# Eight experts' first layer with 192 features contracted as 128 + 64, the 64-row parts of two feature blocks in two row tiles

## The chip, the core and the metric

One core of a Trainium2 chip runs the whole program. The metric is the device time of one execution in microseconds (us), as the median of several runs. All data is float32 but for a few small masks in bfloat16. TensorE (PE) multiplies, VectorE (DVE) and ScalarE (ACT) bring results out of PSUM, GpSimd (POOL) does small elementwise work and issues the indirect DMAs, and SyncE (SP) issues most of the others.

## What is computed

64 sequences of 144 tokens (16 image patches and 128 text tokens) of 192 features pass through two transformer layers. The part that the change touches is the mixture of experts in layer 0. The 9216 tokens are routed in 16 groups of 576 (4 sequences), each for itself, and an expert takes at most 180 tokens of a group:

```python
# per group of tokens: 4 sequences of 144 tokens = 576 tokens, D = 192, 8 experts, F = 768
probs = softmax(xg @ w_router); gate, idx = top_k(probs, 2)
expert_in  = einsum('gsec,gsd->egcd', dispatch, xg)        # [8 experts, g, 180, 192]
h          = relu(einsum('egcd,edf->egcf', expert_in, wi))  # wi [8, 192, 768]
expert_out = einsum('egcf,efd->egcd', h, wo)                # wo [8, 768, 192]
out        = einsum('gsec,egcd->gsd', combine, expert_out)
```

Everything else (patch embedding, the first attention with its mixing of heads, the second attention, the last attention with its feed-forward network and its low-rank part) is the same before and after.

## The kernel before

The program is written engine by engine, with semaphores between the engines. After the patch embedding a loop of 16 iterations (`GROUPS`) runs over groups of 4 sequences; each iteration takes a group through all the layers, one stage after another, and the next iteration starts when the last is done but for its stores. PSUM is used as four slots of two banks each. A list of units (`psum_units`) fixes by hand in which order TensorE fills the slots; `begin` waits until the slot's last reader has emptied it, `filled` and `emptied` are the waits of the readers and writers.

The experts' stage of a group goes like this:

- DVE computes which row of `expert_rows` (a table in HBM of 8 x 180 rows of 192 features) each token goes to. POOL scatters the tokens there with 12 indirect DMAs (L645). SP waits for them (L475) and loads the table back to `xe_tok`, 120 partitions x 12 rows, with three DMAs (L479), one for each third; each has its own semaphore `experts_in[i]`.
- TensorE turns each third (unit `("XT", i)`, L1380): 8 transposes, 4 blocks of rows by 2 halves of 96 features, into 96 partitions x 2 x 480 tokens. DVE (thirds 0 and 2, through the helper `copy`, L894) and ACT (third 1, L701) copy them to `xe`, [96, 2, 1440].
- `hidden(e, part)` (L1383 on) computes the first layer of expert e: for each of the six blocks of 128 hidden features two matmuls, one for each half of 96 input features, with 128 columns of `moe_wi` as weights and the expert's 180 tokens as the moving columns. Blocks 0 to 3 go to unit `("H", e, 0)`, two to a bank, and blocks 4 and 5 to one bank of unit `("H", e, 1)`. Every float32 matmul appears in the trace as two passes, each a weight load (PEld) and a matmul (PE), so an expert has 24 passes.
- ACT (L729) applies the relu to blocks 0 to 3, DVE (L1031) to blocks 4 and 5, into `hid`.
- `EO` (L1405) computes the second layer of the expert before, in two column tiles of 64 weights each (tokens 0 to 63 and 64 to 127 in two halves of the array, then the last 52 tokens by two halves of 96 output features), so 48 passes. DVE copies the result (L894) and SP stores it to `result_rows` with three DMAs (L486).
- The order on TensorE is H0, H1, EO0, H2, EO1, ... H7, EO6, EO7. When all the stores have landed, POOL gathers the result rows back with 12 indirect DMAs (L653) and DVE adds them to `h`; the next layer norm follows.

The weights of the experts are loaded once, ahead of the loop, by POOL: one DMA of `moe_wi` and one of `moe_wo` for each expert (L574, L575), and then some 27 DMAs of other weights. The loads of the first group's tokens by SP (L466 to L471) run at the same time, and POOL's next work is the first layer norm's `rsqrt` (L598).

In the second attention, `score_pair` (L1411 on) is a pair of row tiles already: the queries of one head lie in rows 0 to 63 and those of the next in rows 64 to 127, and the two heads' scores go to two banks. Its matmuls have 72 columns of weights and 144 moving columns (L1420), each followed by two small bfloat16 matmuls that mask the diagonal (L1424).

Of the kernel before, what the change touches and what calls it, by code (L numbers as in the profile page):

```python
# [26 lines left out]
ALU = mybir.AluOpType  # L27
# [101 lines left out]
W_MOE = 16 * (1 + 2 * EXPERTS)  # L129
# [5 lines left out]
def program(nc, a, out):  # L135

    with ExitStack() as ctx:
# [13 lines left out]
        moe_wi = sb("moe_wi", [HT, 2, EXPERTS, FF])  # L151
# [80 lines left out]
        xe_tok = view(R0, SLOT_P, SLOTS // SLOT_P, DIM)  # L232
        xe = view(R3, HT, 2, SLOTS)
# [180 lines left out]
        def _(sp):  # L414
# [58 lines left out]
            def experts(g):  # L473
# [4 lines left out]
                for i in range(3):  # L478
                    sp.dma_start(xe_tok[:, 4 * i:4 * i + 4], exp_v[:, 4 * i:4 * i + 4]).then_inc(experts_in[i], 16)  # L479
# [35 lines left out]
        def _(pool):  # L515
# [57 lines left out]
            for e in range(EXPERTS):  # L573
                pool.dma_start(moe_wi[:, :, e], a["moe_wi"][e]).then_inc(w_moe, 16)  # L574
                pool.dma_start(moe_wo[:, e], a["moe_wo"][e]).then_inc(w_moe, 16)  # L575
# [107 lines left out]
        def _(act):  # L683
# [14 lines left out]
            with act.Fori(0, GROUPS) as g:  # L698
# [27 lines left out]
                copy(("XT", 1), xe[:, :, 480:960], slot(("XT", 1))[0:HT, :, 0:480])  # L726
# [72 lines left out]
        def _(dve):  # L799
# [47 lines left out]
            with dve.Fori(0, GROUPS) as g:  # L847
# [178 lines left out]
                for i in (0, 2):  # L1026
                    copy(("XT", i), xe[:, :, 480 * i:480 * i + 480], slot(("XT", i))[0:HT, :, 0:480])
                for e in range(EXPERTS + 1):
                    if e < EXPERTS:
                        filled(dve, g, ("H", e, 1))  # L1030
                        nc.vector.tensor_scalar(hid[e % 2][:, 4:6].rearrange("p j n -> p (j n)"),  # L1031
                                                slot(("H", e, 1))[:, 0, 0:2 * CAP], 0.0, None, ALU.max)\
# [150 lines left out]
        def _(pe):  # L1183
# [17 lines left out]
            with pe.Fori(0, GROUPS) as g:  # L1201
# [173 lines left out]
                for i in range(3):  # L1375
                    pe.wait_ge(experts_in[i], g * 16 + 16)
                    s = begin(("XT", i))
                    for hf in range(2):
                        for c in range(4):
                            ins = nc.tensor.transpose(s[0:HT, hf, c * SLOT_P:(c + 1) * SLOT_P],  # L1380
                                                      xe_tok[:, 4 * i + c, hf * HT:(hf + 1) * HT], ident[0:SLOT_P, 0:SLOT_P])
                    ins.then_inc(psum_filled, 1)
                def hidden(e, part):  # L1383
                    s = begin(("H", e, part), [("XT", i) for i in range(((e + 1) * CAP - 1) // 480 + 1)])
                    for f in (range(0, 4) if part == 0 else range(4, 6)):
                        for hf in range(2):
                            ins = nc.tensor.matmul(s[:, (f % 4) // 2, (f % 2) * CAP:(f % 2 + 1) * CAP],  # L1387
                                                   moe_wi[:, hf, e, f * 128:(f + 1) * 128],
# [212 lines left out]
```

## Time and profile before

| | |
|---|---|
| time, median of 3 runs | 8006.39 us (7991.42 to 8029.5) |
| the profiled execution's own time | 8002.44 us |
| its span, first to last instruction | 8000.7 us |
| mean granted TensorE clock | 0.861 of 2.4 GHz |
| PE busy | 6503.6 us (81%), 66768 instructions |
| PE weight loads busy | 5618.4 us (70%) |
| DVE, ACT, POOL busy | 3676.2 (46%), 2536.5 (32%), 1630.3 us (20%) |
| DMA | 118089 packets, 117.27 MB, mean 15 GB/s |

The profiled execution's time is 1.7 us over its span. A busy engine in these numbers is one with some instruction in flight: the ends of matmuls are modelled and neighbours overlap, so a row's busy time divided by its count is nearer to what one matmul adds than its mean duration is. The chain that ended last tells which work could not be moved without moving the end; the timeline of one group tells how the stage is made up, as all 16 groups look alike.

### The profile page before, as it was taken

Reading aid. Unit: us, or ns where it says so; the run is one execution under the profiler, and the core shown is the slowest. Engines: PE = TensorE matmul, PEld = TensorE weight load, DVE = VectorE, ACT = ScalarE, POOL = GpSimd, SP = SyncE. Lnnn points to the kernel's source line nnn. Section 1 sums busy time; section 2 is a strip of 40 time slices with the busy share of each in tenths; the row PEclk is TensorE's granted clock in tenths of the full one; section 3 lists DMA queues with packets and bytes.
Section 4 is the critical chain, followed back from the end, with each engine's and each line's share of the span. In section 5 each row is a group of like instructions: output and inputs, shape, how many; then the busy total and the mean of one; then the engine's idle time right before and its main releaser. Section 6 shows DMA issues by size and latency. Waiting matters only on the chain.

```text
span 8000.7 us, 170002 instructions
## 1 busy us (share of the span) xinstructions
PE 6503.6 (81%) x66768; PEld 5618.4 (70%) x66768; DVE 3676.2 (46%) x8889; ACT 2536.5 (32%) x9008; POOL 1630.3 (20%) x1850
## 2 busy tenths in 40 slices
PE   6788887888878788887978878788787887878878
PEld 5677676776767777676767767777677676776767
DVE  3353553535535354353643536445354453544535
ACT  2142332324323242231423314234142341423414
POOL 3112121121212212122130221203112031121311
PEclk8788888888888898887988879889798897988979
DMA  4000000000000000000000000000000000000000
GB/s 110 21 8 15 7 9 21 8 17 5 9 21 8 20 3 10 20 8 21 2 13 16 8 21 2 18 11 8 21 1 19 11 9 21 1 20 9 9 21 4
DMA packets 118089, 117.27 MB, mean 15 GB/s; under 512 B 47292, under 2 KB 106530, under 8 KB 117132
## 3 DMA queue, kind: packets, MB, share of 16 engines
q1 hardware_dynamic: 99676, 61.22, 2.9%
q0 software_dynamic: 16016, 43.50, 2.0%
q8 instruction: 574, 9.40, 0.5%
q14 instruction: 287, 2.35, 0.1%
q10 hardware_dynamic: 1536, 0.79, 0.0%
HBM read 57.83 MB, written 40.82 MB: 12 GB/s over the span
## 4 chain that ended last, share of the span: by engine, by line
PE 47%; issue 35%; POOL 6%; DVE 6%; ACT 3%; DMA 2%; SPq 0%; DVEq 0%; POOLq 0%; ACTq 0%
PE ps L1236 7%; PE ps L1299 6%; PE ps L1387 6%; PE ps L1247 6%; PE ps L1324 5%; PE ps L1405 5%; PE ps L1271 4%; PE ps L1256 3%; POOL arena L653 2%; POOL expert_rows L645 2%; ACT arena L397 1%; PE ps L1216 1%; POOL rstd L598 1%; PE ps L1294 1%; PE ps L1380 1%
## 5 line engine op out<-in xcount | busy, mean ns | idle before, releaser
L701 ACT COPY arena<-ps 72x512 f32<-72x512 f32 (+4 forms) x720 | 389.8, 542 | 2347.4 <-PE ps L1216 1413.6
L894 DVE COPY arena<-ps 72x576 f32<-72x576 f32 (+6 forms) x832 | 496.2, 596 | 1076.6 <-PE ps L1380 328.1
L397 ACT ACTIVATE arena<-ps,negmax 108x144 f32<-108x144 f32 x2048 | 750.7, 381 | 591.6 <-DVE negmax L951 591.6
L1216 PE MATMUL ps<-ident,arena 96*96 96x96 f32 x1344 | 222.0, 328 | 765.8 <-DVE arena L879 636.3
L1216 PEld LDWEIGHTS ps<-ident,arena 96*96 96x96 f32 x1344 | 168.8, 169 | 830.4 <-DVE arena L879 513.8
L598 POOL TENSOR_TENSOR rstd<-var_eps,minus_half 96x3 f32<-96x3 f32 x192 | 168.9, 880 | 2820.3 <-DVE var_eps L872 2779.9
L405 ACT ACTIVATE arena<-ps,negmax 72x144 f32<-72x144 f32 x1536 | 559.2, 370 | 490.4 <-DVE negmax L1051 489.1
L620 POOL TENSOR_TENSOR arena<-arena,mix_in 96x432 f32<-96x432 f32 x512 | 568.1, 1133 | 526.1 <-PE ps L1299 292.7
L1271 PE MATMUL ps<-arena 72*32 72x72 f32 x18432 | 498.5, 241 | 78.7 <-DVE arena L894 34.6
L1299 PE MATMUL ps<-arena 97*108 97x144 f32 (+1 forms) x4096 | 543.8, 285 | 11.6 <-ACT arena L701 11.6
L1271 PEld LDWEIGHTS ps<-arena 72*32 72x32 f32 x18432 | 439.9, 119 | 137.9 <-issue 73.1
L951 DVE TENSOR_REDUCE negmax<-ps 108x4 f32<-108x576 f32 x512 | 384.4, 751 | 317.9 <-PE ps L1299 298.1
L1299 PEld LDWEIGHTS ps<-arena 97*108 97x108 f32 (+1 forms) x4096 | 511.2, 172 | 19.3 <-ACT arena L701 19.3
L1466 PE MATMUL ps<-arena,qkv_w 96*128 96x288 f32 x1536 | 486.6, 466 | 28.4 <-DVE arena L894 16.8
L1387 PE MATMUL ps<-arena,moe_wi 96*128 96x180 f32 x3072 | 502.4, 321 | 0.0
L1387 PEld LDWEIGHTS ps<-arena,moe_wi 96*128 96x128 f32 x3072 | 474.6, 192 | 11.3
L1324 PE MATMUL ps<-mix_out,arena 109*72 109x108 f32 x4096 | 454.3, 267 | 0.0
L1051 DVE TENSOR_REDUCE negmax<-ps 72x4 f32<-72x576 f32 x384 | 289.4, 754 | 333.9 <-PE ps L1424 322.1
L1324 PEld LDWEIGHTS ps<-mix_out,arena 109*72 109x72 f32 x4096 | 411.7, 149 | 18.4 <-issue 3.4
L397 ACT ACTIVATION_READ_ACCUMULATOR arena<-ps,negmax 108x1 f32 x2048 | 422.8, 206 | 0.0
L620 POOL TENSOR_TENSOR arena<-arena,own_head 96x216 f32<-96x216 f32 x512 | 285.1, 581 | 646.0 <-PE ps L1294 425.7
L1466 PEld LDWEIGHTS ps<-arena,qkv_w 96*128 96x128 f32 x1536 | 310.6, 213 | 142.4 <-issue 25.3
(224 smaller groups left out, 12129.5 us busy)
## 6 DMA issues: line engine op xcount, KB each, us to landing
arena<-expert_rows SPq DMA_DIRECT2D x48, 360.0 KB, 5.1
result_rows<-arena SPq DMA_DIRECT2D x128, 96.0 KB
h<-arena SPq DMA_DIRECT2D x16, 432.0 KB, 4.1
out<-h SPq DMA_DIRECT2D x16, 432.0 KB, 3.9
result_rows<-arena SPq DMA_DIRECT2D x256, 19.5 KB
moe_wi<-in_moe_wi POOLq DMA_DIRECT2D x8, 576.0 KB, 14.8
moe_wo<-in_moe_wo POOLq DMA_DIRECT2D x8, 576.0 KB, 16.4
arena<-in_x SPq DMA_DIRECT2D x32, 96.0 KB, 3.1
```

The lines of the kernel that those rows point to most:

```text
L397: ins = nc.scalar.activation(probs0[t % 3][0:RP, i, :], s[0:RP, i // 2, (i % 2) * TOK:(i % 2 + 1) * TOK], ACT.Exp, bias=negmax[t % 3][:, i ...
L405: ins = nc.scalar.activation(p12[s % 3][:, i // 2, i % 2, :], slot(("S1", s))[0:T72, i // 2, (i % 2) * TOK:(i % 2 + 1) * TOK], ACT.Exp, bi ...
L620: ins = nc.gpsimd.tensor_tensor(qg0[t % 3][0:HT, hf, 0:PN * n].rearrange("p (n g) -> p n g", g=n), q[:, hf, c0:c0 + PN].unsqueeze(2).to_br ...
L894: nc.vector.tensor_copy(out_, in_).then_inc(to_empty(key_), 1)
L1216: ins = nc.tensor.transpose(s[0:HT, hf, (j % HALF) * HT:(j % HALF + 1) * HT], src[:, j, hf * HT:(hf + 1) * HT], ident[0:HT, 0:HT])
L1236: ins = nc.tensor.matmul(s[0:m, c, 0:CH], w(hf), x[0:HT, hf, c * CH:(c + 1) * CH], start=(hf == 0), stop=(hf == 1))
L1247: ins = nc.tensor.matmul(o[:, j % HALF], x[0:k, f, j * HT:(j + 1) * HT], w[0:k, f, :], start=(f == 0), stop=(f == parts - 1))
L1271: ins = nc.tensor.matmul(s[32 * q:32 * q + 32, hf, e * n + at_col:e * n + at_col + T72], x(mh)[:, hf * HT + 32 * q:hf * HT + 32 * q + 32], ...
L1299: ins = nc.tensor.matmul(s[0:RP, i // 2, (i % 2) * TOK:(i % 2 + 1) * TOK], qg0[t % 3][0:r, hf, i * RP:(i + 1) * RP], k[0:r, hf, b * TOK:(b ...
L1324: ins = nc.tensor.matmul(o, p[:, i, mh * T72:(mh + 1) * T72], mix_out[:], start=True, stop=True)
L1387: ins = nc.tensor.matmul(s[:, (f % 4) // 2, (f % 2) * CAP:(f % 2 + 1) * CAP], moe_wi[:, hf, e, f * 128:(f + 1) * 128], xe[:, hf, e * CAP:( ...
L1466: ins = nc.tensor.matmul(s[0:128, c, 0:CH], qkv1_w[:, hf, 0 if name == "Q1" else 1, cols], fm_x[:, hf, c * CH:(c + 1) * CH], start=(hf == ...
```

## The change

The 192 input features are split as 128 + 64 rather than 96 + 96. For each block of 128 hidden features there is one matmul over features 0 to 127, on the whole array, and one over features 128 to 191, on 64 rows. The 64-row matmuls of blocks 0, 1 and 4 take array rows 0 to 63, those of blocks 2, 3 and 5 take rows 64 to 127; the blocks of one row tile lie in bank 0 of their unit and those of the other in bank 1. An expert still has 12 matmuls. For this the last 64 features of the tokens must lie in partitions 0 to 63 and again in 64 to 127: SP loads features 128 to 191 a second time, behind the 192 of each row (`xe_tok` has 256 columns now), with a DMA of its own for each third, and the second transpose of a block of rows turns columns 128 to 255. The weights of an expert come in with six DMAs in place of one.

```diff
-W_MOE = 16 * (1 + 2 * EXPERTS)
+W_MOE = 16 * (1 + 7 * EXPERTS)
...
-        moe_wi = sb("moe_wi", [HT, 2, EXPERTS, FF])
+        moe_wi_a = sb("moe_wi_a", [128, EXPERTS, FF])
+        moe_wi_b = sb("moe_wi_b", [128, EXPERTS, FT // 2, 128])
+        xe = sb("xe", [128, 2, SLOTS])
...
-        xe_tok = view(R0, SLOT_P, SLOTS // SLOT_P, DIM)
-        xe = view(R3, HT, 2, SLOTS)
+        xe_tok = view(R0, SLOT_P, SLOTS // SLOT_P, 256)
...
                 for i in range(3):
-                    sp.dma_start(xe_tok[:, 4 * i:4 * i + 4], exp_v[:, 4 * i:4 * i + 4]).then_inc(experts_in[i], 16)
+                    sp.dma_start(xe_tok[:, 4 * i:4 * i + 4, 0:DIM], exp_v[:, 4 * i:4 * i + 4]).then_inc(experts_in[i], 16)
+                    sp.dma_start(xe_tok[:, 4 * i:4 * i + 4, DIM:256], exp_v[:, 4 * i:4 * i + 4, 128:DIM]).then_inc(experts_in[i], 16)
...
-                pool.dma_start(moe_wi[:, :, e], a["moe_wi"][e]).then_inc(w_moe, 16)
+                pool.dma_start(moe_wi_a[0:HT, e], a["moe_wi"][e, :, 0]).then_inc(w_moe, 16)
+                pool.dma_start(moe_wi_a[HT:128, e], a["moe_wi"][e, 0:128 - HT, 1]).then_inc(w_moe, 16)
+                for r, cols, at, n in ((0, 0, 0, 2), (0, 4, 2, 1), (64, 2, 0, 2), (64, 5, 2, 1)):
+                    pool.dma_start(moe_wi_b[r:r + 64, e, at:at + n].rearrange("p a b -> p (a b)"),
+                                   a["moe_wi"][e, 128 - HT:HT, 1, cols * 128:(cols + n) * 128]).then_inc(w_moe, 16)
...
-                copy(("XT", 1), xe[:, :, 480:960], slot(("XT", 1))[0:HT, :, 0:480])
+                copy(("XT", 1), xe[:, :, 480:960], slot(("XT", 1))[:, :, 0:480])
...
-                        nc.vector.tensor_scalar(hid[e % 2][:, 4:6].rearrange("p j n -> p (j n)"),
-                                                slot(("H", e, 1))[:, 0, 0:2 * CAP], 0.0, None, ALU.max)\
+                        nc.vector.tensor_scalar(hid[e % 2][:, 4:6], slot(("H", e, 1))[:, :, 0:CAP], 0.0, None, ALU.max)\
...
-                    pe.wait_ge(experts_in[i], g * 16 + 16)
+                    pe.wait_ge(experts_in[i], g * 32 + 32)
...
-                    for hf in range(2):
-                        for c in range(4):
-                            ins = nc.tensor.transpose(s[0:HT, hf, c * SLOT_P:(c + 1) * SLOT_P],
-                                                      xe_tok[:, 4 * i + c, hf * HT:(hf + 1) * HT], ident[0:SLOT_P, 0:SLOT_P])
+                    for c in range(4):
+                        cols = slice(c * SLOT_P, (c + 1) * SLOT_P)
+                        nc.tensor.transpose(s[:, 0, cols], xe_tok[:, 4 * i + c, 0:128], ident[0:SLOT_P, 0:SLOT_P])
+                        ins = nc.tensor.transpose(s[:, 1, cols], xe_tok[:, 4 * i + c, 128:256], ident[0:SLOT_P, 0:SLOT_P])
...
-                def hidden(e, part):
-                    s = begin(("H", e, part), [("XT", i) for i in range(((e + 1) * CAP - 1) // 480 + 1)])
-                    for f in (range(0, 4) if part == 0 else range(4, 6)):
-                        for hf in range(2):
-                            ins = nc.tensor.matmul(s[:, (f % 4) // 2, (f % 2) * CAP:(f % 2 + 1) * CAP],
-                                                   moe_wi[:, hf, e, f * 128:(f + 1) * 128],
-                                                   xe[:, hf, e * CAP:(e + 1) * CAP], start=(hf == 0), stop=(hf == 1))
-                    ins.then_inc(psum_filled, 1)
+                def hidden(e):
+                    turned_ = [("XT", i) for i in range(((e + 1) * CAP - 1) // 480 + 1)]
+                    s = [begin(("H", e, 0), turned_)]
+                    place_of = ((0, 0, 0), (0, 0, 1), (0, 1, 0), (0, 1, 1), (1, 0, 0), (1, 1, 0))
+                    cols = slice(e * CAP, (e + 1) * CAP)
+                    for f, (part, bank, at) in enumerate(place_of):
+                        if f == 4:
+                            s.append(begin(("H", e, 1)))
+                        nc.tensor.matmul(s[part][:, bank, at * CAP:(at + 1) * CAP], moe_wi_a[:, e, f * 128:(f + 1) * 128],
+                                         xe[:, 0, cols], start=(at == 0), stop=False)
+                    for f in (0, 2, 1, 3, 4, 5):
+                        part, bank, at = place_of[f]
+                        r = 64 * bank
+                        ins = nc.tensor.matmul(s[part][:, bank, at * CAP:(at + 1) * CAP], moe_wi_b[r:r + 64, e, 2 * part + at],
+                                               xe[r:r + 64, 1, cols], start=False, stop=(f not in (0, 2)))
+                        if f in (3, 5):
+                            ins.then_inc(psum_filled, 1)
```

## Rows read from the trace of the kernel before

**Rows 1.** The page: busy engines, and the chain that ended last by engine and line

```profile
PE 6503.6 (81%) x66768; PEld 5618.4 (70%) x66768; DVE 3676.2 (46%) x8889; ACT 2536.5 (32%) x9008; POOL 1630.3 (20%) x1850
PE 47%; issue 35%; POOL 6%; DVE 6%; ACT 3%; DMA 2%; SPq 0%; DVEq 0%; POOLq 0%; ACTq 0%
```

**Rows 2.** The chain in the second group: start us, us, what

```profile
740.75 3.86 DMA arena<-expert_rows
744.65 5.09 PE ps L1380 x24
749.74 7.71 PE ps L1387 x48
757.45 3.09 PE ps L1405 x48
760.54 3.86 PE ps L1387 x24
764.40 3.09 PE ps L1405 x48
...
799.14 6.05 PE ps L1405 x96
805.22 0.47 DVE arena L894
...
806.53 1.41 DMA result_rows<-arena
```

**Rows 3.** Timeline of PE, one expert: start us, us, engine, line, operation, count

```profile
760.47 3.93 PE L1387 MATMUL ps<-arena,moe_wi 96*128 96x180 f32 x24
764.33 3.16 PE L1405 MATMUL ps<-moe_wo,arena 128*64 128x192 f32 x48
767.42 3.93 PE L1387 MATMUL ps<-arena,moe_wi 96*128 96x180 f32 x24
```

**Rows 4.** Timeline of the weight loads, and of PE at the change from EO to H

```profile
761.03 3.09 PEld L1387 LDWEIGHTS ps<-arena,moe_wi 96*128 96x128 f32 x20
...
760.47 0.19 PEld L1387 LDWEIGHTS ps<-arena,moe_wi 96*128 96x128 f32 x1
...
760.29 0.25 PE L1405 MATMUL ps<-moe_wo,arena 128*64 128x96 f32 x2
...
760.73 0.47 PE L1387 MATMUL ps<-arena,moe_wi 96*128 96x180 f32 x2
```

**Rows 5.** Timeline of PE and its weight loads at one `score_pair`, narrow windows

```profile
861.92 0.34 PE L1420 MATMUL ps<-arena 64*72 64x144 f32 x1
861.92 0.35 PE L1420 MATMUL ps<-arena 64*72 64x144 f32 x2
861.92 0.48 PE L1420 MATMUL ps<-arena 64*72 64x144 f32 x4
861.92 0.21 PEld L1420 LDWEIGHTS ps<-arena 64*72 64x72 f32 x4 [0.39 <-issue]
```

**Rows 6.** The same score pair: the pass before it, and its third pass

```profile
861.59 0.41 PE L1466 MATMUL ps<-arena,qkv_w 96*128 96x288 f32 x1
861.92 0.46 PE L1420 MATMUL ps<-arena 64*72 64x144 f32 x3
```

**Rows 7.** Busy time by stretch: engines, granted clock, DMA share, GB/s

```profile
745.00:749.00 4.00, 4.00 (x22) 3.78 (x21) 1.15 (x1) 0.82 (x1) 0.00 (x0) 0.50 0.42 93
749.50:753.60 4.10, 4.10 (x26) 4.10 (x25) 1.15 (x1) 0.77 (x1) 0.00 (x0) 0.89 0.02 4
743.50:746.50 3.00, 1.85 (x9) 1.63 (x10) 0.00 (x0) 0.00 (x0) 0.00 (x0) 0.50 1.03 228
38.00:48.00 10.00, 4.70 (x23) 4.17 (x22) 1.38 (x3) 0.00 (x0) 0.00 (x0) 0.79 0.77 149
```

**Rows 8.** Timeline: the router's weight loads, 96 columns each

```profile
715.58 3.92 PEld L1356 LDWEIGHTS ps<-router_w,arena 96*96 96x96 f32 x24
```

**Rows 9.** Timeline: the experts' units' readers, with idle time before, and H0

```profile
746.52 1.15 DVE L894 COPY arena<-ps 96x960 f32<-96x960 f32 x1 [18.31 <-PE ps L1380]
...
749.53 7.92 PE L1387 MATMUL ps<-arena,moe_wi 96*128 96x180 f32 x48
...
763.22 0.77 ACT L729 ACTIVATE arena<-ps 128x720 f32<-128x720 f32 x1 [6.18 <-PE ps L1387]
...
764.44 0.53 DVE L1031 TENSOR_SCALAR arena<-ps 128x360 f32<-128x360 f32 x1 [3.39 <-PE ps L1387]
```

**Rows 10.** SP's issues of the experts' rows, their landing, and the wait on them

```profile
740.75 1.39 SPq L479 DMA_DIRECT2D arena<-expert_rows  x3
DMA to landing us min/median/max: 3.8/5.1/6.3
...
746.30 3.03 PEld L1380 LDWEIGHTS ps<-ident,arena 120*96 120x96 f32 x16 [0.22 <-issue]
```

**Rows 11.** Timeline ahead of the loop, POOL and DVE

```profile
51.73 0.68 POOL L574 DMA_DIRECT2D moe_wi<-in_moe_wi  x1
...
74.57 0.52 POOL L587 DMA_DIRECT2D fc_b<-in_fc_b  x1
...
96.95 0.88 DVE L862 BATCH_NORM_STATS2 stats<-arena 96x6 f32<-96x192 f32 x3 [20.64 <-DMA arena<-in_txt]
...
98.78 0.88 POOL L598 TENSOR_TENSOR rstd<-var_eps,minus_half 96x3 f32<-96x3 f32 x1 [23.69 <-DVE var_eps L872]
```

More of the change, by code:

```diff
@@ L1026, in _ @@
                 for i in (0, 2):
-                    copy(("XT", i), xe[:, :, 480 * i:480 * i + 480], slot(("XT", i))[0:HT, :, 0:480])
+                    copy(("XT", i), xe[:, :, 480 * i:480 * i + 480], slot(("XT", i))[:, :, 0:480])
                 for e in range(EXPERTS + 1):
@@ L1392, in _ @@
                 for e in range(EXPERTS + 1):
                     if e < EXPERTS:
-                        hidden(e, 0)
-                        hidden(e, 1)
+                        hidden(e)
                     if e >= 1:
```

## The prediction

> **What bounds the kernel now.** First the page [rows 1]: PE is busy 81% of the span and holds 47% of the chain that ended last; the other engines are busy 20 to 46%. "Issue" (35%) is mostly PE time too, in places where the chain stepped back along PE. That is an average, so next the chain of one group [rows 2]. In the experts' stage it runs through the load of `expert_rows` (3.86 us), the 24 passes of the transposes (5.09), then H and EO in turn without a gap until 805.22, and from there to the stores and gathers. Nothing else stands in it for 60 us: a microsecond taken from PE between 744.65 and 805.2 ends the stage a microsecond earlier, and what follows (last copy, store, gathers, layer norm) hangs on that end and moves with it. All groups look like this one, so what one gains counts 16 times. ACT and DVE, the readers of H, sat idle 6.18 and 3.39 us before a read of 0.77 and 0.53 us [rows 9]: they are no bound.
>
> **An expert now.** The period is 6.95 us, from 760.47 to 767.42 [rows 3]. Twenty weight loads of H take 3.09 us, the last itself 0.19, so a pass adds (3.09 - 0.19)/19 = 0.1526 us [rows 4], and 24 passes 3.66 us. Two EO in a row take 6.05, one 3.09 [rows 2]: EO is 2.96 us of streaming. The rest, 6.95 - 3.66 - 2.96 = 0.33 us, is the two changes between whole array and column tiles. The one into H can be read alone: the last EO passes (96 columns, so 0.081 us by the pitch) start at 760.29, H's second pass should start 0.081 + 0.153 later, at 760.53, and starts at 760.73 [rows 4]. A change into matmuls with 128 columns of weights costs 0.20 us, the one into 64-column weights the remaining 0.13.
>
> **Part 1, the passes.** The six 128-row matmuls are 12 passes of the same 180 columns and 128 weight columns; I take their pitch at 0.1526 too, since EO's passes use 128 rows and stream at the same pace per column (below): 1.83 us. The twelve 64-row passes are six slots of two if the two row tiles run at once. No H matmul does that yet, but `score_pair` does [rows 5]: a window of 5 ns at 861.92 holds one pass, a window to 861.97 two, so the second starts within 0.05 us of the first; the third starts by 862.11 [rows 6], and the fourth ends 0.02 us after it. So the four passes of 144 columns start within some 0.21 us; one after another at 0.122 us each (144/180 of the pitch) they would start over more than 0.36. The four weight loads lie within 0.21 us, so the loads of the two tiles ran at once too. The column pairs of EO stream at 2.96/(12 x 1.5) = 0.164 us for 192 columns, a full pair at the pitch of one. So a slot costs 0.1526 (six 0.92 us). Bounds: 0.1526 and 0.305 (no overlap). I take the low one, the nearest row being the same kind of instruction on the same tiles. An expert drops from 3.66 to 2.75 us: 0.915 x 8 = 7.32 us a group.
>
> **Part 2, the changes of tiling.** Each expert has one more change, whole array to row tiles; the change into EO starts from row tiles instead. H0 and H1 follow each other, so one change back is new too: 9 in a group. In `score_pair` the change from the whole array reads: the 288-column pass starts at 861.59 and adds 0.244, the next tile's second pass is due 0.122 after that, at 861.96, and starts by 862.11 [rows 6]: 0.15 us for 72 weight columns, between the 0.13 of 64 and the 0.20 of 128. I take 0.20: 9 x 0.20 = 1.80 us. Bounds 0.09 (only what doesn't grow with the weights) and 0.30.
>
> **Part 3, the second load of features 128 to 191.** SP issues six DMAs instead of three, 1.39/3 = 0.46 us each [rows 10]; the last issue is at some 743.3, before its engines are free, so the issue is hidden behind the transfers. The packets are not: in the stretch 743.5 to 746.5 the 16 engines are fully busy (share 1.03) at 228 GB/s, which in packets of 768 bytes is 1.03 x 16/297 = 55 ns each [rows 7]. The first third releases PE at 744.65, and the third third was waited for so little that the 16 later transposes ran in one piece, 0.22 us idle before them [rows 10]: the transposes already go at the pace of the load. The change adds 1440 packets of 256 bytes. The nearest row is the patches' load, 192-byte pieces from the same memory by the same queue: 0.77 x 16 x 192/149 = 15.9 ns [rows 7]. Between 15.9 at 192 and 55 at 768 bytes a straight line gives 20 ns: 1440 x 20/16 = 1.8 us later for the last third, all of it on the path, since TensorE takes the thirds in order and H0 stands behind them. Bounds 1.4 us (15.9 ns) and 5.0 us (55 ns). A page of the Trainium skill, DMA: Bandwidth & Descriptors (Specifications), asks for at least 512 B a transfer for line rate; if each 256-byte packet took what 512 bytes take on that line (38 ns), the term would be 3.4 us. The patches' 12 bytes per ns against 14 for 768 bytes speak for the small price.
>
> **Part 4, the transposes.** As many passes as before, now 128 columns of weights. At the half clock that holds here (0.50 [rows 7]) 24 loads of 96 columns take 3.92 us, some 0.16 each [rows 8], so 128 need 0.21 against today's 5.09/24, 0.20 without the tail. Only the last third's eight are not hidden by the load: 0.1 us. The copies keep their 960 elements per partition (1.15 us [rows 9]) and only grow in partitions; the relu of blocks 4 and 5 keeps its 360: nothing, and the idle times of rows 9 hide much more than either could add.
>
> **Part 5, clock and start.** In this group the clock rises early in H0 (0.89 granted in 749.5 to 753.6, 0.50 in 745 to 749 [rows 7]). H0 now begins 1.9 us later after transposes with short waits in them; it could find the clock up (gain 0.4 us) or still down through all of H0 (2.3 us more). I take nothing and keep both ends. Ahead of the loop POOL issues 40 more DMAs, at 0.53 us (74.57 + 0.52 - 51.73 over some 43) 21 us: it is done at about 96.3 instead of 75.1, and its next work is asked for at 98.78 [rows 11]; 2.5 us of cover. At 0.66 us each it would be 2.7 us late. The first tokens' load, which holds DVE until 96.95, shares the DMA engines with these weights and may end a few us earlier or later. Once in the run: nothing, bounds -5 and +5.
>
> **Sum.** 7.32 - 1.80 - 1.8 - 0.1 = 3.6 us a group, x 16 = 58 us. The profiled execution took 8002.4 us (its span plus 1.7), 4 under the median of the three runs. 8002 - 58 = 7944; by the median 7948. I say 7946.
>
> **Rivals.** *Weight loads in turn.* If the two tiles' loads of 128 columns share one way in, a slot takes two loads, 2 x 0.105 (rows 8 by 128/96 and half the time at full clock) = 0.21 us: 8 x 6 x 0.06 = 2.8 us a group back, 0.8 left: 7992. Against it the loads of rows 5. Chance 0.08. *A tile's load waits for its own matmul.* Then a slot is 0.105 + 0.153 = 0.258 us, an expert's H 3.38, a group gains 8 x 0.28 - 3.7 = -1.5 us: 8028. In `score_pair` the first tile's second pass comes at most 0.19 us after its first [rows 6]; with both loads (72 columns, 0.06 us) in the open it would be 0.24. The rule stands in the Trainium skill, TensorE: Matmul & The Clock Gate (Part 3, what overlaps): loads overlap running matmuls only for other row groups. By that rule H would not hold 0.1526 today, where every pass and load has the same rows. Chance 0.03. *Dear packets.* 5.0 us for the second load leave 0.4 us: 7998. Chance 0.09. *The row tiles don't overlap* in these accumulating, 128-column passes: nothing is gained and the changes and the load are paid, 3.7 us a group, +59: 8061, slower. It decides from a slot of 0.23 us upwards, where 8 x (1.83 - 6s) = 3.7. Rows 5 speak against it; for it only that nothing here shows 128 columns on 64 rows. Chance 0.09. *More than forecast:* cheaper changes (0.09), 1.4 us for the load and the clock up give 5.3 us a group, 7918.
>
> **Chances.** Forecast, 7918 to 7970 with its bounds: 0.71. Range: the two middling rivals are taken in, the two dearest (0.12) are not: 7918 to 8000. A measurement can tell about 0.5%, 40 us, from no change. Faster by more (under 7966): 0.68, the forecast less a little for a mix of small prices. Slower by more (over 8046): 0.09. Same: 0.23.
>
> **What would show it.** H of one expert 3.14 us to EO's start instead of 3.86, the 12 later passes in pairs that start within some 0.05 us, a period of 6.24 us; H0 starting 10.7 us after SP's first issue of `expert_rows` instead of 8.8 (749.53 - 740.75 [rows 9, 10]), and EO7 ending 3.6 us sooner after that issue. Wrong if the pairs start 0.15 us apart, if the last third lands over 3 us later, or if H0 stays at half clock.

## The result and the profile after

The changed kernel takes 7895.59 us (median of 4 runs, 7877.53 to 7925.78) against 8005.92 us (7991.42 to 8029.5) before: ratio 0.9863, 95% interval 0.9823 to 0.9903. The forecast was faster, 7946 us. The gain is 110 us where 58 were predicted, and the time lies below the range of 7918 to 8000. So the sign held, and so did the overlap of the row tiles behind it. The size did not: the second load of the tokens was priced too high, and a part of the gain that the prediction has no term for lies outside the experts' stage.

The page of the changed kernel, its rows for [rows 1]:

```profile
PE 6387.9 (81%) x66768; PEld 5471.6 (69%) x66768; DVE 3675.7 (47%) x8889; ACT 2536.5 (32%) x9008; POOL 1648.0 (21%) x1890
PE 46%; issue 35%; POOL 7%; DVE 6%; ACT 3%; DMA 2%; SPq 1%; DVEq 0%; POOLq 0%
```

The same 66768 passes, and PE is busy 116 us less. Its chain of waits in the second group (start us, us, what), which answers to [rows 2]:

```profile
731.05 4.90 DMA arena<-expert_rows
...
748.56 2.03 PE ps L1398 x12
750.59 1.11 PE ps L1403 x12
751.70 3.09 PE ps L1420 x48
...
790.26 1.41 DMA result_rows<-arena
```

H is now two pieces, 2.03 us of whole-array passes (L1398) and 1.11 us of row-tiled ones (L1403), together the forecast 3.14. (L1420 is EO here.) PE's timeline for one expert, and for a window of 10 ns at the start of the row-tiled passes, which answers to [rows 3, 5]:

```profile
748.49 2.10 PE L1398 MATMUL ps<-xe,moe_wi_a 128*128 128x180 f32 x12
750.52 1.19 PE L1403 MATMUL ps<-xe,moe_wi_b 64*128 64x180 f32 x12
751.63 3.16 PE L1420 MATMUL ps<-moe_wo,arena 128*64 128x192 f32 x48
754.72 2.10 PE L1398 MATMUL ps<-xe,moe_wi_a 128*128 128x180 f32 x12
...
750.52 0.42 PE L1403 MATMUL ps<-xe,moe_wi_b 64*128 64x180 f32 x2
```

The period is 754.72 - 748.49 = 6.23 us (forecast 6.24). Two passes start within 10 ns of each other, and six such slots at the forecast 0.1526 us each are 0.92 of the 1.11 us. The rival "row tiles don't overlap" is out, and with it the two on weight loads.

The load and the transposes in the second group (timeline of SP and PE; the last column is idle time before and its releaser), which answers to [rows 9, 10]. They are followed by the windows of the same stretch (stretch, us, busy time of PE, weight loads, DVE, ACT, POOL, granted clock, DMA share, GB/s):

```profile
729.61 0.34 SPq L480 DMA_DIRECT2D arena<-expert_rows  x1
...
732.32 1.00 SPq L481 DMA_DIRECT2D arena<-expert_rows  x1
...
734.00 0.46 PE L1385 MATMUL ps<-ident,arena 120*128 120x120 f32 x1 [18.15 <-DMA arena<-expert_rows]
...
736.06 0.46 PE L1385 MATMUL ps<-ident,arena 120*128 120x120 f32 x1 [0.20 <-DMA arena<-expert_rows]
...
737.84 0.18 PEld L1385 LDWEIGHTS ps<-ident,arena 120*128 120x128 f32 x1 [0.29 <-DMA arena<-expert_rows]
...
739.10 0.27 PE L1386 MATMUL ps<-ident,arena 120*128 120x120 f32 x1
739.21 2.00 PE L1398 MATMUL ps<-xe,moe_wi_a 128*128 128x180 f32 x12
```

```profile
734.00:738.50 4.50, 4.30 (x20) 3.64 (x21) 1.16 (x1) 0.54 (x1) 0.00 (x0) 0.50 0.72 160
738.60:742.00 3.40, 3.40 (x28) 3.19 (x28) 1.16 (x1) 0.32 (x1) 0.00 (x0) 0.96 0.02 5
```

Each third is now waited for, briefly, as forecast (0.20 and 0.29 us idle). But H0 starts 739.21 - 729.61 = 9.6 us after SP's first issue, not 10.7, and it finds the granted clock up: 0.96 over the last transposes and the start of H0, where [rows 7] had the rise within H0.

### Where the 114 us between the two profiled spans are

8000.7 us before, 7886.9 after. The two spans are cut at the first gather of each group and the first scatter of the next, which both kernels have in the same number and order (the scatters themselves, 219 us in all, take the same time in both):

| stretch | before | after | change | forecast |
|---|---|---|---|---|
| start to first scatter | 230.9 | 226.8 | -4.1 | 0 (-5 to +5) |
| experts' stage, last scatter issue to first gather, x16 | 1118.9 | 1036.3 | -82.6 | -58 |
| rest of the loop, first gather to next first scatter, x15 | 6151.9 | 6126.2 | -25.7 | 0, not considered |
| after the last gather | 280.0 | 278.8 | -1.2 | 0 |

In the stage, means of the 16 groups: from H0 to the last EO pass 55.31 us became 49.56, so -5.75 (forecast -5.52); from SP's first issue to H0 8.88 became 9.47, so +0.6 (forecast +1.9). That is the 5.2 us a group against 3.6. The rest of the loop has no changed instruction in it, yet takes 26 us less. Windows of PE over single groups of it (stretch, us, PE busy and passes, granted clock, DMA share, GB/s), with the sum of all 15 (the windows are rounded to 0.1 us). Before:

```profile
808.40:1219.40 411.00, 344.10 (x3552) 0.87 0.03 7
...
sum 6151.90, PE 5144.14; mean PE 342.94
```

After:

```profile
792.10:1202.10 410.00, 342.43 (x3552) 0.86 0.03 7
...
5178.20:5584.10 405.90, 339.04 (x3552) 0.88 0.03 7
...
sum 6125.90, PE 5117.79; mean PE 341.19
```

The passes are the same 3552 a group, and PE's busy time in them is 26 us less, the whole difference. What differs is how long TensorE is granted 0.50 (1.2 GHz): summed over the clock records of these 15 stretches, 1651.7 us before and 1587.3 after. A group's stretch takes 407.8 to 411.6 us before and 405.7 to 411.3 after, and six of the 15 in the changed kernel are shorter than any before.

### The profile page after: what moved, and what is told of

It is laid out like the page before. It is cut to its first block, busy times and chain, and to the rows that moved or that the text cites. A ratio compares the mean times of both kernels' runs of the same rounds, so it can differ in the third digit from the quotient of the medians.

```text
span 7886.9 us, 170010 instructions
## 1 busy us (share of the span) xinstructions
PE 6387.9 (81%) x66768; PEld 5471.6 (69%) x66768; DVE 3675.7 (47%) x8889; ACT 2536.5 (32%) x9008; POOL 1648.0 (21%) x1890
## 4 chain that ended last, share of the span: by engine, by line
PE 46%; issue 35%; POOL 7%; DVE 6%; ACT 3%; DMA 2%; SPq 1%; DVEq 0%; POOLq 0%
PE ps L1241 7%; PE ps L1304 6%; PE ps L1252 6%; PE ps L1329 6%; PE ps L1420 5%; PE ps L1276 4%; PE ps L1398 3%; PE ps L1261 3%; POOL arena L659 2%; POOL expert_rows L651 2%; PE ps L1403 2%; ACT arena L398 1%; PE ps L1221 1%; POOL rstd L604 1%; PE ps L1299 1%
## 5 line engine op out<-in xcount | busy, mean ns | idle before, releaser
L707 ACT COPY arena<-ps 72x576 f32<-72x576 f32 (+3 forms) x704 | 374.5, 532 | 1890.3 <-PE ps L1221 1409.2
L900 DVE COPY arena<-ps 128x144 f32<-128x144 f32 (+6 forms) x800 | 459.3, 574 | 741.5 <-PE ps L1420 326.2
L965 DVE TENSOR_TENSOR arena<-arena,rinv 108x576 f32<-108x576 f32 x512 | 398.4, 778 | 17.8
L1420 PE MATMUL ps<-moe_wo,arena 128*64 128x192 f32 (+1 forms) x6144 | 401.1, 288 | 0.0
```

The costliest lines, as they stand in the source:

```text
L900: nc.vector.tensor_copy(out_, in_).then_inc(to_empty(key_), 1)
L1420: ins = nc.tensor.matmul(s[64 * c:64 * c + 64, 0, to:to + width], hid[(e - 1) % 2][:, f, starts[c]:starts[c] + 64], moe_wo[:, e - 1, f, at ...
```

## The experiments

The expectations below name theories. In the first two, theory A says that this second part of the gain is luck: the clock falls and rises at other places in each execution. Theory B says that the change itself makes the rest of the loop faster. From the padded kernels on, theory A says something else: the same work meets more or less half-clock time depending on the length of the group's period, whatever made it longer or shorter. Theories S and R are about the start, where the first tokens land sooner. By S the tokens' packets share the DMA engines with rows of 18432 bytes of another weight in the kernel before, and the changed kernel issues these later. By R it is the smaller packets of the experts' own weights that let the tokens through. The runs, in one table (us; the ratio is to the kernel before on the same chip; "rest" and its half-clock time as above):

| run | median | ratio [95%] | span | stage | rest | half clock in rest | first scatter |
|---|---|---|---|---|---|---|---|
| before again | 8006.75 | 0.9994 [0.9985, 1.0003] | 8015.7 | 1118.1 | 6163 | 1687 | 235.6 |
| after again | 7882.25 | 0.9845 [0.9831, 0.9858] | 7880.5 | 1038.3 | 6118 | 1573 | 227.0 |
| one row tile | 7994.24 | 0.9988 [0.9978, 0.9997] | 7981.5 | 1149.8 | 6117 | 1575 | 223.5 |
| no second load | 7891.62 | 0.9858 [0.9843, 0.9873] | 7887.5 | 1029.0 | 6134 | 1622 | 227.1 |
| before + 1.97 us | 7986.27 | 0.9978 [0.9968, 0.9987] | 7972.9 | 1145.5 | 6108 | 1568 | 228.6 |
| after + 5.01 us | 7992.44 | 0.9984 [0.9975, 0.9994] | 7992.1 | 1119.0 | 6148 | 1656 | 225.8 |
| tiles in blocks | 7951.91 | 0.9935 [0.9919, 0.9952] | 7949.8 | 1094.4 | 6135 | 1617 | 223.2 |
| other weights first | 7892.29 (one) | - | 7890.5 | 1039.3 | 6125 | 1593 | 227.9 |
| copied rows | 7892.62 | 0.9880 [0.9863, 0.9896] | 7892.3 | 1027.9 | 6143 | 1630 | 223.9 |
| copied and late | 7903.85 | 0.9889 [0.9872, 0.9905] | 7906.0 | 1029.2 | 6144 | 1620 | 234.3 |
| after + 1.97 us | 7954.19 | 0.9955 [0.9941, 0.9970] | 7949.3 | 1070.6 | 6161 | 1672 | 226.4 |

**Both kernels again**, unchanged (no edit), for what repeats.

> The kernel before, unchanged, for its own spread. Outside the experts' stage the two profiled executions differ by 26 us in 15 groups (6151.9 against 6126.2 us from the first gather of a group to the first scatter of the next), and by 64 us in the time that TensorE had the half clock there (1651.7 against 1587.3). Theory A, the clock falls and rises at other places in each execution and the 26 us are one draw of that: another execution of this kernel can come out anywhere within some 6120 to 6160 us there, with about 0.37 us for each us of half clock. Theory B, the change itself makes the rest of the loop faster: this execution is at 6150 again, within 5 us. Experts' stage (last scatter to first gather, 16 groups) 1119 us again by both; ratio of the times 1.00 within 0.3%.

> The changed kernel, unchanged. Theory A: experts' stage 1036 us again; the rest of the loop anywhere within 6120 to 6160 us and on the same line against its half-clock time; over five rounds the ratio is that of the stage and the start alone plus half the rest's share at most, 0.987 to 0.989. Theory B: rest of the loop at 6126 within 5 us and a ratio of 0.986.

Windows over the rest of the loop as above, one group and the sum, for the changed kernel's second profile:

```profile
2738.00:3144.20 406.20, 339.17 (x3552) 0.88 0.03 7
...
sum 6117.70, PE 5109.84; mean PE 340.66
```

The changed kernel's ratio, 0.9845, came out lower than the 0.987 to 0.989 that luck would have given, with the same pattern in the profile: rest 45 us shorter than in the second profile of before (6163). So the extra gain is no luck of one execution, and that it would shrink on repetition was wrong. Theory B's figures missed a little too: 6163 where it had 6150, and 6118 where it had 6126, give or take 5. The two profiles of one kernel differ by 8 to 11 us in the rest.

**One row tile**: every 64-row part in the same row tile. The blocks of the second bank then use other blocks' weights, so the kernel computes something else with the same number and shapes of passes.

```diff
-                        r = 64 * bank
+                        r = 0
```

> The changed kernel, but all six 64-row matmuls of an expert use array rows 0 to 63 (the blocks of the second bank read the other blocks' weights, so the result is another). If the gain is the overlap of two row tiles, the 12 passes take 12 x 0.1526 = 1.83 us instead of 0.92: 0.92 us more for each expert, period 7.15 us, the stage 7.3 us longer in each group, 117 us in all, and the kernel 35 us slower than the one before. If loads of a row tile can't be hidden behind its own matmuls, a pass takes about 0.26 us: 2.2 us more for each expert, 280 us in all. If the gain came from the 128-row matmuls or from elsewhere, hardly a change.

The chain in the second group (start us, us, what):

```profile
749.97 2.02 PE ps L1403 x12
752.00 3.09 PE ps L1420 x48
755.09 2.03 PE ps L1398 x12
757.12 2.02 PE ps L1403 x12
```

The row-tiled piece takes 2.02 us instead of 1.11, and the median is 7994.24 - 7882.25 = 112 us above the changed kernel's, where 8 x 0.91 x 16 = 117. The stage is 7.0 us a group longer. So the overlap of the two row tiles is the cause of the stage's gain: without it the stage takes 1149.8 us, 31 more than before the change. The kernel as a whole is yet no slower than before, where 35 us more were expected (ratio 0.9988): its rest is 6117 us, 35 to 46 less than before, with no overlap in it, and the start and the end are shorter too. The shorter rest is the matter of the padded kernels below. The run shows besides that weight loads with the same rows as the running pass are hidden as well: 12 passes of 180 columns with 12 loads of 128 take 2.02 us, which is 12 times 0.1526 and 0.19 for the change of tiling.

**No second load**: what the load of features 128 to 191 into columns 192 to 255 costs. Rows 64 to 127 then hold what was there before, so this kernel leaves out a part of the tokens.

```diff
-                    sp.dma_start(xe_tok[:, 4 * i:4 * i + 4, DIM:256], exp_v[:, 4 * i:4 * i + 4, 128:DIM]).then_inc(experts_in[i], 16)
...
-                    pe.wait_ge(experts_in[i], g * 32 + 32)
+                    pe.wait_ge(experts_in[i], g * 16 + 16)
```

> The changed kernel without the second load of features 128 to 191 and without the wait for it; the rows 64 to 127 of the second half then hold what was there before, so that part of the result is another. My prediction had 1.8 us a group for this load, 29 us in all. The trace of the changed kernel says less: the third third's transposes begin 1.05 us later after SP's first issue than before, H0 0.6 us later, so 10 us in all (0.13%), the other 0.45 us being given back by a clock that is up for the last transposes. Stage 1026 us rather than 1036 if that is right, 1007 if the load cost what I had predicted.

The stage is 7 to 9 us shorter in all (0.45 to 0.6 a group), where 16 x 1.8 = 29 was forecast, and the measured time no better: the rest of the loop gave 8 to 16 us back. H0 starts 8.87 us after the first issue against 9.47, though the third third's transposes begin 0.8 us sooner (7.31 against 8.11): in 13 of the 16 groups they then run at half clock to their end, while with the load in place the clock is up before H0 in 12 of 16.

**Before with a pad**: the kernel before, with one operation on GpSimd between the last scattered result and the first gather of each group, in the path of the loop, whose only effect is time.

```diff
+                nc.gpsimd.memset(arena[0:HT, 0:2250], 0.0)
```

> The kernel before with one memset of 2250 columns on POOL ahead of the gather in each group (1.9 us by the rate of the other memsets), so that the stage has the length that the one-row-tile kernel has (about 71.8 us from last scatter to gather); nothing else of the change is in it. The rest of the loop took 6152 and 6163 us in two executions of the kernel before, 6117 to 6134 in the four of changed kernels, one of which has a longer stage than before; all six lie on one line against the half-clock time there. Theory A, the place at which each stage falls against the clock's changes depends on the length of the group's period, and the 35 us are that: with the padding the rest comes down to 6110 to 6140 us, so that the kernel loses nothing or gains up to 10 us for 30 us of padding. Theory B, something in the changed matmuls or transposes speeds up what follows: the rest stays at 6150 to 6163 and the kernel is 30 us slower (ratio 1.004).

**After with a pad**: the same line in the changed kernel with 5900 columns, which gives the group back the period that it had before.

```diff
+                nc.gpsimd.memset(arena[0:HT, 0:5900], 0.0)
```

> The changed kernel with a memset of 5900 columns at the same place (5.1 us), so that its period is that of the kernel before. Theory A: the rest goes up to 6145 to 6165 us, and the kernel is 82 + 30 us slower than the changed one, back at 7995 to 8005 (ratio 0.998 to 1.000). Theory B: the rest stays at 6118 to 6126 and the kernel is at 7965 (0.9945).

Before with the pad: the pad as a group of instructions (line, engine, operation, count | busy us, mean ns | idle before), then the windows:

```profile
L651 POOL MEMSET arena<- 96x2250 f32 x16 | 31.5, 1971 | 0.0
```

```profile
6225.80:6632.00 406.20, 339.03 (x3552) 0.87 0.02 7
...
sum 6107.70, PE 5100.15; mean PE 340.01
```

The windows of after with the pad:

```profile
1793.10:2208.00 414.90, 347.79 (x3552) 0.85 0.03 7
...
sum 6148.10, PE 5140.32; mean PE 342.69
```

The first is the strongest result of the study. 31.5 us of waiting were added on the path, and the kernel before became 16 us faster (7986.27 against 8002.26, ratio 0.9978). Its stage is 27 us longer, and the untouched rest 44 to 55 us shorter than in the two profiles without the pad. Eleven of its 15 groups take 405.6 to 407.1 us there, lengths that the changed kernel's groups have too and none of the unpadded kernel before, without one instruction of the change. The second is the mirror: 16 x 5.01 = 80 us of padding cost 97 to 110 us, and the rest went from 6118 and 6126 to 6148, near the kernel before's. So the rest follows the length that the pad gives the period, and not the changed instructions.

**Tiles in blocks**: the same row-tiled passes, first all of one tile, then all of the other.

```diff
-                    for f in (0, 2, 1, 3, 4, 5):
+                    for f in (0, 1, 4, 2, 3, 5):
```

> The changed kernel with the 64-row matmuls of one row tile in a block (blocks 0, 1, 4) and then those of the other (2, 3, 5), rather than in turn. If TensorE starts passes of the second tile while those of the first wait, whatever stands between, the time is that of the changed kernel (period 6.23 us). If it keeps to the order of the program and only neighbours overlap, one slot of six passes overlaps, the expert's period grows by up to 5 x 0.153 = 0.76 us and the kernel by up to 97 us. In the first score pairs two float32 and two bfloat16 passes stand between the tiles and don't hinder, so I expect no change or little (under 0.2 us a period).

PE's timeline, and the same line in two windows that end at 752.99 and 753.02:

```profile
750.57 2.10 PE L1398 MATMUL ps<-xe,moe_wi_a 128*128 128x180 f32 x12
752.60 1.59 PE L1403 MATMUL ps<-xe,moe_wi_b 64*128 64x180 f32 x12
754.12 3.16 PE L1420 MATMUL ps<-moe_wo,arena 128*64 128x192 f32 x48
...
752.60 0.57 PE L1403 MATMUL ps<-xe,moe_wi_b 64*128 64x180 f32 x2
...
752.60 0.83 PE L1403 MATMUL ps<-xe,moe_wi_b 64*128 64x180 f32 x4
```

A miss: under 0.2 us an expert was expected, 0.41 came (period 6.64 against 6.23). The passes of one tile start 0.15 us apart, so of the two that start between 752.99 and 753.02 one is the first tile's third and the other the second tile's first. The second tile starts only some 0.4 us in, and then its first pass, the seventh in the program, is ahead of the fourth. So the overlap depends on the order of issue: in turn the 12 passes take 0.92 us and in blocks 0.41 more, a little under half of what one tile alone loses (0.91).

**Other weights first**: POOL issues the second layer's and the last layers' weights ahead of the experts'. The block moved as it stands:

```diff
-            pool.dma_start(router_w[:], a["router_w"]).then_inc(w_moe, 16)
-            for e in range(EXPERTS):
...
+            pool.dma_start(router_w[:], a["router_w"]).then_inc(w_moe, 16)
+            for e in range(EXPERTS):
```

> The changed kernel, but POOL issues the other layers' weights ahead of the experts'. The first tokens land at 85.8 to 89.9 us in the changed kernels against 97.0 and 100.7 in the kernel before, and POOL ends its issues at 94.3 rather than 75.1. Theory S: the tokens' packets share the engines with rows of 18432 bytes of qkv1_w (1.25 us each) in the kernel before, and the changed kernel issues those later. Then here the tokens land after those rows again or among them, at 92 to 101 us, or, if the rows are all through by 74 us when the tokens are issued, at 84 to 88 us with POOL still at 94.3 as the bound. Theory R: it is the experts' weights themselves (smaller packets, fewer bytes a second) that let the tokens through: landing at 84 to 90 us. In both, layer norm's first rsqrt is at 94.3 or later.

The start in the timeline of the changed kernel, then of this one: SP's last load of the first tokens, DVE and POOL.

```profile
73.37 0.43 SPq L472 DMA_DIRECT2D arena<-in_txt  x1
...
85.82 0.88 DVE L868 BATCH_NORM_STATS2 stats<-arena 96x6 f32<-96x192 f32 x3 [12.27 <-DMA arena<-in_txt]
...
93.77 0.52 POOL L593 DMA_DIRECT2D fc_b<-in_fc_b  x1
94.35 1.73 POOL L604 TENSOR_TENSOR rstd<-var_eps,minus_half 96x3 f32<-96x3 f32 x2
```

```profile
79.12 0.43 SPq L472 DMA_DIRECT2D arena<-in_txt  x1
...
93.10 0.88 DVE L868 BATCH_NORM_STATS2 stats<-arena 96x6 f32<-96x192 f32 x3 [13.61 <-DMA arena<-in_txt]
...
94.93 0.89 POOL L604 TENSOR_TENSOR rstd<-var_eps,minus_half 96x3 f32<-96x3 f32 x1 [0.60 <-DVE var_eps L878]
```

In the changed kernel the first tokens are there at 85.82 instead of 96.95 [rows 11], and POOL, busy with its 40 extra issues until 94.29, is the new bound of the start: it starts its rsqrt behind them, at 94.35 instead of 98.78. With the other weights first the tokens land at 93.10, 7.3 us later than that, and DVE's result is waited for again. Both theories missed this. The rows of 18432 bytes ran from 52.5 to 60.1 us here, long before the tokens were issued, and for that case S had a landing at 84 to 88 us; R had 84 to 90. Of the 7.3 us, 5.7 are SP's, whose last issue comes at 79.12 instead of 73.37. From there to the landing it is 14.0 us against 12.4, and 20.8 in the kernel before (from 76.15 to 96.95), where the long rows ran from 86.5 to 94.7 us beside the tokens. That fits theory S for the kernel before, but no run separates it, and why SP issues sooner in one kernel than in another stays open.

**Copied rows**, for a version without the second load: the transposes of features 128 to 191 fill 64 partitions, and the reader writes them twice.

```diff
-                copy(("XT", 1), xe[:, :, 480:960], slot(("XT", 1))[:, :, 0:480])
+                filled(act, g, ("XT", 1))
+                nc.scalar.copy(xe[:, 0, 480:960], slot(("XT", 1))[:, 0, 0:480])
+                for r in (0, 64):
+                    ins = nc.scalar.copy(xe[r:r + 64, 1, 480:960], slot(("XT", 1))[0:64, 1, 0:480])
+                ins.then_inc(to_empty(("XT", 1)), 1)
```

> The changed kernel without the second load: the second transpose of a block of rows takes 64 columns, and the reader of the unit (DVE for thirds 0 and 2, ACT for third 1) copies it twice, to partitions 0 to 63 and 64 to 127 of xe, three copies of 480 elements instead of one of 960. Without the load the stage took 1029 us instead of 1036 to 1038; if the longer copies (some 2.0 us for a third instead of 1.15) stay hidden behind the later thirds' transposes, the stage is 1029 again, and if H0 waits for one of them it is 1036 or more. The time as a whole depends on where the clock's changes then fall: 7870 to 7895 us.

**Copied and late**: that, and the 21 loads of the last layers' weights moved from POOL's queue to ACT's, behind a wait for the first tokens.

```diff
+            act.wait_ge(h_loaded, 96)
...
+                act.dma_start(t_, a[n]).then_inc(w_ffn, 16)
...
+                pe.wait_ge(w_ffn, W_FFN)
```

> As the kernel above, and ACT instead of POOL issues the 21 loads of the last layers' weights, once the first tokens have landed. The first tokens were there at 85.8 to 89.9 us and waited for POOL until 94.4. With the loads on ACT, POOL is free at about 84 and the first rsqrt starts at 87.5 to 91.6, 3 to 7 us sooner, if ACT (21 issues, about 10 us from 86 on) doesn't become the next to be late: its first copy follows the first transposes, at about 92 to 96. I expect 3 to 6 us less to the first scatter (222 to 224 us); the clock's share as above. It is the fastest in sum by this reckoning, 7865 to 7890 us.

Its timeline at the start, POOL, ACT and PE:

```profile
89.81 0.89 POOL L596 TENSOR_TENSOR rstd<-var_eps,minus_half 96x3 f32<-96x3 f32 x1 [5.88 <-DVE var_eps L882]
...
93.33 6.15 ACTq L701 DMA_DIRECT2D r_in_w<-in_r_in_w  x1
...
106.77 2.13 ACTq L703 DMA_DIRECT2D fc_b<-in_fc_b  x1
...
110.37 0.63 ACT L707 COPY arena<-ps 96x576 f32<-96x576 f32 x1
...
111.14 5.37 PE L1269 MATMUL ps<-qkv_w,arena 96*72 96x192 f32 x16 [11.50 <-ACT arena L707]
```

The copies are hidden and the stage is the shortest of all (1028 us, 10 under the changed kernel's second profile), but the time is no better than the changed kernel's, since the rest grew by 16 to 27. In the second the rsqrt comes 4.5 us sooner, as expected, and the start ends 7 us later all the same: ACT stands in its own issues, one of them 6.15 us long, until 108.9, and PE waits 11.50 us for ACT's first copy. The first scatter was expected at 222 to 224 and came at 234.3.

**After with the short pad**: the changed kernel with the pad that made the kernel before faster.

```diff
+                nc.gpsimd.memset(arena[0:HT, 0:2250], 0.0)
```

> The changed kernel with the shorter memset of 2250 columns (1.97 us by its time in the padded kernel before). 31 us more in the stages. Theory A (half-clock time in the rest of the loop depends on the period): the rest moves, somewhere between 6100 and 6165 us, against 6118 to 6126 unpadded, and lies on the line of the other runs, 5457 + 0.419 x half-clock time, within 6 us. Without such an effect the kernel takes 7882 + 31 = 7913 us; with it, 7895 to 7950.

```profile
1291.80:1706.90 415.10, 347.81 (x3552) 0.85 0.03 7
...
sum 6161.30, PE 5153.09; mean PE 343.54
```

It costs 7954.19 less 7882 to 7896, so 58 to 72 us, for 31.5 us of padding (by the ratios to before 0.9 to 1.1%), just above the top of what was expected; the rest, 6161, lies within 6 us of the expected line. The same pad took 16 us from one kernel and puts 58 or more on the other: its effect is not its length.

Over the 13 profiles of this case the rest of the loop lies on a line against its half-clock time, rest = 5438 + 0.43 x half clock (correlation 0.978, this run 2 us off it, the farthest 7.5). By that line each us at half clock goes with 0.43 us of the stretch. Between before and after (1652 and 1587) it gives 28 us, and 26 were measured.

What the length does is seen when the profiles are put in the order of their stage, in us a group:

| stage a group | runs | rest |
|---|---|---|
| 64.2 to 64.3 | copied rows, copied and late, no second load | 6134 to 6144 |
| 64.8 to 65.0 | after, after again, other weights first | 6118 to 6126 |
| 66.9 | after + 1.97 us | 6161 |
| 68.4 | tiles in blocks | 6135 |
| 69.9 | before, before again, after + 5.01 us | 6148 to 6163 |
| 71.6 to 71.9 | before + 1.97 us, one row tile | 6108 to 6117 |

Kernels with different instructions and the same length agree within 15 us, and as the length grows the rest goes up and down by up to 55. Nor does it matter where the time was added: one row tile has it in H, before + 1.97 us in a wait behind the last result. Most rows rest on one profile of each kernel.

## Why the prediction was right in its direction and wrong in its size

- **What bounds the kernel:** held. A microsecond taken from PE in the stage came off the stage.
- **Part 1, the passes:** held. Pairs start within 10 ns, and the six passes of an expert that a single row tile no longer overlaps took 2.02 - 1.11 = 0.91 us, 0.152 each. Of the forecast 7.32 us a group the single row tile took back 7.0 to 7.1. All three rivals on the tiles are out.
- **Part 2, changes of tiling:** held as a sum. From H0 to the last EO the gain is 5.75 us against 7.32 - 1.80 = 5.52. The chain's pieces give each change by itself: 2.03 less 12 x 0.1526 is 0.20 into the whole array, 1.11 less 0.92 is 0.19 into the row tiles, 3.09 less 2.96 is 0.13 into EO. The 0.23 over the sum fits the clock: counted from H0's start, TensorE stood at half clock for 0.69 us a group before and 0.23 after, and in 12 of 16 groups the clock is up before H0.
- **Part 3, the second load: mis-sized.** The term was 1.8 us; in the open it is 0.45 to 0.6. The price of a 256-byte packet was right (20.5 ns in the second group's records against the 20 estimated), but I added it to an unchanged cost for the rest. The 768-byte packets went down from 52.4 to 47.6 ns each, and over the 16 groups the last third lands 8.04 us after the first issue instead of 7.01, +1.0. Nor did the transposes already go at the pace of the load: the last third had landed 0.27 us before its first transpose in the kernel before, and only 0.07 in the changed one, so the last transposes start 0.8 us later. Of these some 0.2 are earned back, since they and H0 then find the clock up. The Trainium skill, DMA: Bandwidth & Descriptors (Specifications), asks for at least 512 B a transfer for line rate. The trace agrees that the smaller packets move less: 12.5 bytes per ns at 256 bytes, 16.1 at 768. But my reading of it, that a 256-byte packet costs what 512 bytes do, is not borne out: the 38 ns it would be are nearly twice the 20.5 measured.
- **Part 4, the transposes:** wrong in its small term. Transposes with loads of 128 columns keep the pitch of 0.20 us at half clock that those with 96 had. The forecast 0.21 scaled a pitch by weight columns that did not set it.
- **Part 5, clock and start:** I took nothing; the clock came out at the gain's end (it is in Parts 2 and 3), and the start 4 us sooner, within the -5 to +5. The cover that I named for POOL's 40 issues, DVE's wait until 96.95, did shrink, by 11 us, and POOL did become the bound of the start. The first rsqrt came sooner because the tokens were there and POOL was done at 94.3, where I had 96.3.
- **The sum: the step that failed most.** It held everything outside the stage and the start at its old length. 26 us in the first pair of profiles, 45 in the second, came off stretches that the change does not touch. The padded kernels show that this follows the length of the group's period, and the clock records that it goes with the half-clock time. No part of the prediction asked what a shorter period does to the other 410 us of a group, although [rows 7] showed half and full clock within the same group, and the page a mean of 0.86. With this term between -50 and +50 us the range would have held the time.

By terms, in the profiled spans: 58 forecast, 25 more in the stage (about 21 of it Parts 3 and 4, 4 in H), 26 in the rest, 5 at start and end: 114.

**Left open.** Which period is best, and how to tell before running: two pads moved the rest in opposite directions, and other lengths were not tried. Why a group takes 406 us at one time and 411 at another within one run, and what links the period's length to the half-clock time, was not shown. No version here is faster than the changed kernel; two with a shorter stage (no second load, copied rows) are level with it in time, and by the ratio copied rows is 0.2 to 0.4% behind.

## What to carry to other kernels

Two blocks that contract half the rows ran at the price of one here, 12 passes in 0.92 us instead of 1.83, when they stood in two row tiles and were issued in turn, pass by pass. Issued in blocks, nearly half of the overlap was gone. In a looped kernel whose TensorE clock goes up and down within a group, look for a second term of a small local gain or loss, the half-clock time of the untouched stretches: here it moved the time by up to 0.7% of the run, with either sign. Run a padded version of the kernel before as a control before giving the whole difference to an edit.

## What the hardware did that I had not expected

- 1.97 us of waiting in each of 16 groups makes the kernel before faster, 0.9978 [0.9968, 0.9987], and costs the changed one about twice its length.
- When the passes of a row tile are issued in a block, the second tile starts some 0.4 us in, with the third of the first tile's six passes, and so ahead of three that stand before it in the program.
- One DMA issue on ACT's queue took 6.15 us when it stood behind other loads, and held ACT's work for it.
- Packets of 768 bytes became quicker, 52.4 to 47.6 ns in the second group, when packets of 256 bytes (20.5 ns) were put between them in the same queue.
